# Four of eight experts with a split second product, front work moved to ScalarE

### What is the reference?

```python
# 8-expert layer (twice); x is layer-normed on entry, and normed once more inside
xn = (x - mu) * rsqrt(var + EPS) * ln_gamma + ln_beta
abel_out = gelu(xn @ abel_w + abel_b)
logits = xn @ moe_gate_w + moe_gate_b
topw, topi = top_k(logits, 2); topw = softmax(topw)
w_dense = sum(one_hot(topi, 8) * topw[..., None], axis=-2)
h = gelu(einsum('bsd,edh->ebsh', xn, ew1) + eb1[:, None, None, :])      # hidden 256
eo = einsum('ebsh,ehd->ebsd', h, ew2) + eb2[:, None, None, :]
moe_out = einsum('ebsd,bse->bsd', eo, w_dense)
for i in range(3):
    moe_out = moe_out @ expm(gens[i])
gate = sigmoid(concat([abel_out, moe_out]) @ gc_w + gc_b)
out = x + abel_out * (1 - gate) + moe_out * gate
# 32-expert layer (twice): one expert per token, hidden 32
y = relu(relu(x @ w1[e] + b1[e]) @ w2[e] + b2[e])   # e = argmax(x @ router_w.T + router_b)
```

### What does the change do?

Experts 1, 3, 5 and 7 get a split second product. Setup makes a high and a low fp32r part of their weights, and in each chunk ScalarE copies the GELU's result to a high part and VectorE subtracts it for the low part; three fp32r matmuls a block take the place of one fp32 matmul. In the 8-expert stages ScalarE instead of VectorE makes the normalised tile, the kept input, and the transposed tile with its high part. GpSimd makes the powers first in a chunk and no longer after the first addition, and it makes a shift for ScalarE's form of the normalising. Slots are renumbered. In the 32-expert stages one 128-row selection tile takes the place of two tiles, and one VectorE instruction a chunk goes. Setup loads and prepares the tables for that.

```diff
+SPLIT = (1, 3, 5, 7)
...
     rot=7, first_abel_mm=2, turn=6, logits=10, w_turn=14,
 
-    first_abel=5, abel=11, gate=10, pair=12, w_kept=15,
-
-    first_bias=4, dots_abel=2, dots_moe=7, difference=7, mix=9, keep_input=15, moments=1, normed=3, keep=4, split=6,
-    route_pair=9, route_weights=12,
-
-    power=0)
+    first_abel=5, normed=4, keep=7, gate=9, pair=12, abel=13, w_kept=15, keep_input=15,
+
+    moments=0, dots_abel=2, first_bias=4, dots_moe=7, difference=7, low=8, mix=10, route_pair=10, route_weights=12)
...
 SCALE = HEAD ** -0.5
 ROOM = 3 * TOKENS + 4 * CH
 BLOCKED = 2.0 ** 100
+OTHER, PICK_HI, PICK_LO = (slice(32 * k, 32 * k + 32) for k in range(3))
+B1_HI, B1_LO = 96, 97
...
+        self.ew2_hi, self.ew2_lo = (sb(f"ew2_{k}", [P, len(SPLIT) * HC, P], F32R) for k in ("hi", "lo"))
...
-        self.chosen_t, self.blocked_t = sb("chosen_t", [2 * E1, 2, CH], F32R), sb("blocked_t", [P, 2, CH], F32R)
+        self.chosen_t = sb("chosen_t", [P, 2, CH], F32R)
...
+                    pool.wait_ge(ew2_high, 1)
+                    nc.gpsimd.tensor_tensor(chip.ew2_lo[:].rearrange("p (a b) d -> p a (b d)", b=HC), ew2_odd, chip.ew2_hi[:].rearrange("p (a b) d -> p a (b d)", b=HC).bitcast(F32),
+                                            ALU.subtract).then_inc(ew2_low, 1)
...
+                    act.wait_ge(loaded_ew2, 16)
+                    nc.scalar.activation(chip.ew2_hi[:].rearrange("p (a b) d -> p a (b d)", b=HC), ew2_odd, ACT.Copy).then_inc(ew2_high, 1)
...
+            nc.gpsimd.tensor_scalar(chip.minus_mean[:], chip.moments[:, p, :, 0], -1.0, 0.0, ALU.mult,
+                                    ALU.add).then_inc(self.r_step, 1)
+            pool.wait_ge(self.r_step, self.r_steps * n + 4)
+            nc.gpsimd.tensor_tensor(chip.norm_shift[:, p, :], chip.minus_mean[:], chip.r_std[:, p, 1, :],
+                                    ALU.mult).then_inc(self.r_step, 1)
+            nc.gpsimd.tensor_tensor(chip.mean_r[:], chip.minus_mean[:], chip.r_std[:, p, 0, :],
                                     ALU.mult).then_inc(self.r_step, 1)
             nc.gpsimd.tensor_scalar(chip.keep_scale[:, p, :], chip.r_std[:, p, 0, :], 0.5, 1.0, ALU.mult,
                                     ALU.add).then_inc(self.r_step, 1)
-            wait_alone(pool, self.r_step, self.r_steps * n + 4, chip.sem("pool_passed"))
-            nc.gpsimd.tensor_scalar(chip.keep_shift[:, p, :], chip.mean_r[:], -0.5, 0.0, ALU.mult,
+            wait_alone(pool, self.r_step, self.r_steps * n + 6, chip.sem("pool_passed"))
+            nc.gpsimd.tensor_scalar(chip.keep_shift[:, p, :], chip.mean_r[:], 0.5, 0.0, ALU.mult,
...
+    def normed_by_scalar(self, act, c, p):
+
+        nc, chip, n = self.chip.nc, self.chip, self.base + c
+        if known(c) != 0:
+            act.wait_ge(self.turned, n)
+        wait_alone(act, self.r_step, self.r_steps * n + 5, chip.sem("act_passed"))
+        for t in range(TPC):
+            nc.scalar.activation(chip.xs[:, t, :].unsqueeze(1), chip.x[:, bass.ds(TPC * c + t, 1), :], ACT.Identity,
+                                 bias=chip.norm_shift[:, p, t:t + 1], scale=chip.r_std[:, p, 1, t:t + 1]).then_inc(
+                                     self.xs_ready, 1)
...
+    def keep_and_high_by_scalar(self, act, c, p):
+
+        nc, chip, n = self.chip.nc, self.chip, self.base + c
+        act.wait_ge(self.turned, n + 1)
+        nc.scalar.activation(chip.xt[:, p, :], self.turn_bank[:], ACT.Identity, bias=chip.cols[:, COL["beta"]],
+                             scale=chip.cols[:, COL["gamma"]]).then_inc(self.xt_ready, 1)
+        act.wait_ge(self.xt_ready, self.xt_steps * n + 1)
+        nc.scalar.activation(chip.xt_hi[:, p, :], chip.xt[:, p, :], ACT.Copy).then_inc(self.xt_ready, 1)
+
+    def low_step(self, dve, c, p):
+
+        nc, chip, n = self.chip.nc, self.chip, self.base + c
+        dve.wait_ge(self.xt_ready, self.xt_steps * n + 2)
+        nc.vector.tensor_tensor(chip.xt_lo[:, p, :], chip.xt[:, p, :], chip.xt_hi[:, p, :].bitcast(F32),
+                                ALU.subtract).then_inc(self.xt_ready, 1)
...
-        nc.vector.tensor_tensor(chip.chosen[:], across(chip.iota_row[:].unsqueeze(1), [P, TPC, 2 * E1]),
+        nc.vector.tensor_tensor(chip.chosen[:, :, OTHER], across(chip.iota_row[:, OTHER].unsqueeze(1), [P, TPC, E1]),
+                                across(chip.best_at[:, :, 0:1], [P, TPC, E1]), ALU.not_equal).then_inc(
+                                    self.route_step, 1)
+        picks = slice(PICK_HI.start, PICK_LO.stop)
+        nc.vector.tensor_tensor(chip.chosen[:, :, picks], across(chip.iota_row[:, picks].unsqueeze(1),
+                                                                 [P, TPC, 2 * E1]),
                                 across(chip.best_at[:, :, 0:1], [P, TPC, 2 * E1]), ALU.is_equal).then_inc(
                                     self.route_step, 1)
-
-    def route_last(self, dve, c, p):
-
-        nc, chip, n = self.chip.nc, self.chip, self.base + c
-        dve.wait_ge(self.rows_kept, n + 1)
-        nc.vector.tensor_scalar(chip.blocked_t[0:E1, p, :], chip.chosen_t[0:E1, p, :].bitcast(F32), -1.0, None,
-                                ALU.add).then_inc(self.blocked_made, 1)
...
             def out_product(c, e):
                 n = E0 * (base + c) + e
-                pe.wait_ge(gelu_done, HC * n + HC)
                 wait(pe, weighted_done, n - 1)
-                for j in range(HC):
-                    u = HC * e + j
-                    last = nc.tensor.matmul(chip.bank[OUT[e % 2]][:], chip.ew2[:, u, :], hid[:, u % 8, :],
-                                            start=j == 0, stop=j == HC - 1)
+                if e in SPLIT:
+                    i = HC * SPLIT.index(e)
+                    pe.wait_ge(lo_done, SPLITS * (base + c) + i + HC)
+                    k = 0
+                    for j in range(HC):
+                        for w, v in ((chip.ew2_hi, chip.hid_hi), (chip.ew2_hi, chip.hid_lo),
+                                     (chip.ew2_lo, chip.hid_hi)):
+                            last = nc.tensor.matmul(chip.bank[OUT[e % 2]][:], w[:, i + j, :], v[:, i + j, :],
+                                                    start=k == 0, stop=k == 5)
+                            k += 1
+                else:
+                    pe.wait_ge(gelu_done, HC * n + HC)
+                    for j in range(HC):
+                        u = HC * e + j
+                        last = nc.tensor.matmul(chip.bank[OUT[e % 2]][:], chip.ew2[:, u, :], hid[:, u % 8, :],
+                                                start=j == 0, stop=j == HC - 1)
                 last.then_inc(out_done, 1)
...
+            def high_parts(c, e):
+                wait(act, out_done, E0 * (base + c) + e - 7)
+                for j in range(HC):
+                    u = HC * e + j
+                    i = HC * SPLIT.index(e) + j
+                    act.wait_ge(gelu_done, U0 * (base + c) + u + 1)
+                    nc.scalar.activation(chip.hid_hi[:, i, :], hid[:, u % 8, :], ACT.Copy).then_inc(hi_done, 1)
+
+            def keep_input(c, p):
+
+                wait_alone(act, x_new, TPC * (base + c), chip.sem("act_passed"))
+                for t in range(TPC):
+                    nc.scalar.activation(kept[:, t, :].unsqueeze(1), x[:, bass.ds(TPC * c + t, 1), :], ACT.Identity,
+                                         bias=chip.keep_shift[:, p, t:t + 1],
+                                         scale=chip.keep_scale[:, p, t:t + 1]).then_inc(kept_done, 1)
...
+                if slot == AT0["keep_input"] - (3 if known(c) == NCH - 1 else 0):
+                    keep_input(c, p)
+                if f is front:
+                    if slot == AT0["normed"]:
+                        f.normed_by_scalar(act, n, q)
+                    if slot == AT0["keep"]:
+                        f.keep_and_high_by_scalar(act, n, q)
...
+                    if e in SPLIT:
+                        high_parts(c, e)
...
-            def keep_input(c, p):
-
-                wait(dve, x_new, TPC * (base + c))
-                for t in range(TPC):
-                    nc.vector.tensor_scalar(kept[:, t, :].unsqueeze(1), x[:, bass.ds(TPC * c + t, 1), :],
-                                            chip.keep_scale[:, p, t:t + 1], chip.keep_shift[:, p, t:t + 1],
-                                            ALU.mult, ALU.add).then_inc(kept_done, 1)
+            def low(c, e):
+
+                for j in range(HC):
+                    i = HC * SPLIT.index(e) + j
+                    dve.wait_ge(hi_done, SPLITS * (base + c) + i + 1)
+                    nc.vector.tensor_tensor(chip.hid_lo[:, i, :], hid[:, (HC * e + j) % 8, :],
+                                            chip.hid_hi[:, i, :].bitcast(F32), ALU.subtract).then_inc(lo_done, 1)
...
                         f.moments_step(dve, n, q)
-                    if slot == AT0["normed"]:
+                    if slot == AT0["normed"] and f is not front:
```

(101 more changed lines are left out.)

7 lines of the change are left out of this document (removed).

### What did one profiled run look like?

The page is one execution under the profiler, slowest core; times in us unless marked ns, Lnnn a source line. Parts: engine busy times, 40 slices in busy tenths (PEclk is TensorE's granted clock), DMA queues, the critical chain, the costliest instruction groups (busy, mean ns, idle before and its releaser), DMA issues. The chain is left out here.

```text
span 954.5 us, 14576 instructions
## 1 busy us (share of the span) xinstructions
PE 859.2 (90%) x3803; PEld 601.7 (63%) x3803; DVE 674.7 (71%) x2291; ACT 367.2 (38%) x611; POOL 280.9 (29%) x343
## 2 busy tenths in 40 slices
PE   3889999999996886999999999799999777799998
PEld 3776656556564665665565666477777437677776
DVE  4966767767667796477676777677777694768784
ACT  1224443444442452434444434233333357133333
POOL 3514344444333242244443443210101344110000
PEclk9999999999997898999999999999999998999999
DMA  7022022222120000222210222000000000000001
GB/s 255 25 90 87 27 67 89 89 89 64 34 80 3 1 0 1 89 89 89 90 63 29 85 89 90 0 1 1 0 0 0 0 1 1 1 12 11 22 11 34
DMA packets 25613, 43.15 MB, mean 45 GB/s; under 512 B 2721, under 2 KB 7265, under 8 KB 25314
## 3 DMA queue, kind: packets, MB, share of 16 engines
q1 hardware_dynamic: 25570, 42.64, 13.9%
HBM read 40.20 MB, written 2.36 MB: 45 GB/s over the span
## 5 line engine op out<-in xcount | busy, mean ns | idle before, releaser
L902 ACT ACTIVATE room<-bank,cols 128x512 f32<-128x512 f32 x256 | 171.7, 687 | 202.8 <-PE bank L824 201.8
L834 PE MATMUL bank<-room,ew 128*128 128x512 f32 x512 | 240.2, 593 | 0.0
L1085 POOL TENSOR_TENSOR room<-room 128x512 f32<-128x512 f32 x108 | 138.2, 1279 | 264.7 <-DVE room L950 264.7
L824 PE MATMUL bank<-xt_hi,ew_hi 128*128 128x512 f32 x256 | 146.4, 572 | 1.7 <-PEq L1314 1.1
L834 PEld LDWEIGHTS bank<-room,ew 128*128 128x128 f32 x512 | 93.6, 190 | 70.6 <-issue 63.1
L950 DVE SCALAR_TENSOR_TENSOR room<-bank,cols,room 128x512 f32<-128x512 f32 x128 | 95.4, 746 | 47.1 <-PE bank L834 45.1
L1229 DVE SCALAR_TENSOR_TENSOR hid_lo<-bank,hid_hi 128x512 fp32r<-128x512 f32 x128 | 86.7, 687 | 52.9 <-ACT hid_hi L1201 52.0
L1201 ACT ACTIVATE hid_hi<-bank 128x512 fp32r<-128x512 f32 x128 | 76.3, 596 | 115.7 <-PE bank L1144 114.4
L824 PE MATMUL bank<-xt_hi,ew_lo 128*128 128x512 f32 x256 | 102.4, 400 | 0.0
L824 PE MATMUL bank<-xt_lo,ew_hi 128*128 128x512 f32 x256 | 101.9, 398 | 0.0
L512 DVE TENSOR_SCALAR xs<-x,moments,r_std 128x128 f32 (+1 forms) x192 | 78.3, 468 | 30.5 <-POOL keep_shift L502 25.7
(11 more groups left out here) (220 smaller groups left out, 1363.5 us busy)
## 6 DMA issues: line engine op xcount, KB each, us to landing
room<-w_rows_dram SPq DMA_DIRECT2D x128, 256.0 KB, 4.5
out<-x SPq DMA_DIRECT2D x8, 256.0 KB, 2.3
room<-in_ew SPq DMA_DIRECT2D x1, 1024.0 KB
ew<-in_ew SPq DMA_DIRECT2D x1, 1024.0 KB, 4.8
room<-in_w SPq DMA_DIRECT2D x2, 512.0 KB
mats<-in_mats SPq DMA_DIRECT2D x1, 596.0 KB, 5.3
rows<-in_rows SPq DMA_DIRECT2D x1, 340.5 KB, 4.0
w_rows_dram<-w_rows SPq DMA_DIRECT2D x16, 16.0 KB
```

The lines of the kernel that those rows point to most:

```text
L824: last = nc.tensor.matmul(chip.bank[H[u % 4]][:], w[:, u, :], v[:, p, :], start=k == 0, stop=k == 2)
L834: last = nc.tensor.matmul(chip.bank[OUT[e % 2]][:], chip.ew2[:, u, :], hid[:, u % 8, :], start=j == 0, stop=j == HC - 1)
L902: nc.scalar.activation(hid[:, u % 8, :], chip.bank[H[u % 4]][:], ACT.Gelu, bias=chip.cols[:, COL["eb1"]][:, u:u + 1]).then_inc(gelu_done, 1)
L1085: nc.gpsimd.tensor_tensor(moe[:, p, :], moe[:, p, :], weighted[:, e % 2, :], ALU.add).then_inc(moe_added, 1)
```

### What were the times without the change?

| | busy us | share | instructions |
|---|---|---|---|
| TensorE matmul (PE) | 859.2 | 90% | 3803 |
| TensorE weight load (PEld) | 601.7 | 63% | 3803 |
| VectorE (DVE) | 674.7 | 71% | 2291 |
| ScalarE (ACT) | 367.2 | 38% | 611 |
| GpSimd (POOL) | 280.9 | 29% | 343 |
| GELU of a hidden block, L902, 128x512 | 171.7 | | 256, 687 ns each |

### What was predicted before the run?

TensorE was taken to set the pace in the two 8-expert stages. 961.2 - 20 (split products) - 7 (shorter waits) + 5 (late low parts) = 939 us, 930 to 951 in 8 of 10 cases; faster 0.90.

### Faster or slower?

The edit cost 1.7% of the run time.

The changed kernel takes 978.36 us (median of 4 runs, 974.4 to 979.82), against 961.01 us before on the same chip. The ratio is 1.0173 (95% interval 1.014 to 1.0205): 1.7% slower, where 2.3% faster was forecast. The profiled execution took 977.16 us.

A forecast was written before the change was run, and what follows sets the result against it.

The forecast's parts named there:

- TensorE's saving: In the 8-expert stages, six fp32r matmuls replace the plain second product: 0.32 us per split expert, 20 us in all.
- The gain from the front work: 8-expert stages: TensorE's waits for normalised tile (0.46 us) and routing weights (0.56) shrink by half, 7 us over some 14 chunks.
- VectorE's load, called "level": Per 8-expert chunk, VectorE gets eight subtractions of about 0.69 us but loses four 0.59 us instructions and the copies.
- The chain that I did price: GELU, copy and subtraction, about 3.5 us, must fit between hidden layer and second product, about 4.5 us; charged 5 us.
- the way to the other side: ScalarE and VectorE miss the second product by about 0.8 us, 64 times: 51 us, ending near 985; slower given 0.07.
- the full clock: In the two 8-expert stages TensorE was taken as busy 38.5 of 40 us at full granted clock.
- held by the squarings: Setup is held by the chain of squarings, so the change there gives about nothing.

### Why was the prediction wrong?

**TensorE's saving was right.** Six fp32r matmuls instead of the plain fp32 product take 1.40 instead of 1.72 us per split expert, 20 us in all 64. With GpSimd's additions cut to 16 columns a chunk falls from 27.63 us (same kernel, no expert split) to 26.35, which is the four times 0.32 us.

**The gain from the front work was right in kind and too small in size.** I had put 7 us on shorter waits for the normalised tile and the routing weights. With the split alone taken back the kernel took 948.1 us against 960.4 before on the same chip, 12 us less, though its setup had grown by 3.7 us. A chunk fell from 29.03 to 27.63 us; both waits, 1.0 us a chunk together, were gone.

**The step that failed is VectorE's load, called "level", with the low-part subtractions priced at 0.69 us.** That price came from an instruction of the same form that ran while GpSimd was idle. In its new place the low-part subtraction takes 1103 ns in the mean: it reads two tiles from SBUF, and it starts when the weighing ahead of it ends, which is also what releases GpSimd's addition of 1.28 us. For experts 3, 5 and 7 the first of two subtractions takes 0.68 us and the second 1.76. In numbers, 128 times (1103 - 692) ns is 53 us more of VectorE's time than forecast. As an amount of work the load was level: with the additions cut to 16 columns VectorE was busy 19.5 us in a chunk, against 20.7 before the change (28.64 of 40 us, in a chunk of 28.9). And the additions take 19 us more than before (157.3 against 138.2).

**What this did to the end, and the main cause.** VectorE's instructions stand in one order: for expert 5 the routing of the next chunk, then the two low parts, then the weights of the routing, for which TensorE waits. That wait grew from 0.56 to 2.04 us a chunk, 26.5 us in all against 7.6, and behind 8 of the 12 waits of 2 us TensorE's granted clock fell to half for three to four us, and the six whole chunks behind such a fall took 30.4 to 30.7 us instead of 28.9. The main cause of the slower time is this hold-up between VectorE and GpSimd. With the subtraction's first input taken from PSUM, and nothing else changed in the instructions or their order, the subtraction took 681 ns, the additions 1295, the wait fell to 0.37 us, and the kernel took 934.9 us, 0.9759 of the kernel before instead of 1.0173. The Trainium skill, page "SBUF — State Buffer", section "SBUF: two separate sides", says that VectorE and GpSimd share a pair of ports as an exclusive lock for a whole instruction, also where a VectorE instruction has two SBUF inputs and GpSimd's reads SBUF. The trace agrees: the subtractions with two SBUF inputs last up to 1783 ns, and of 124 with one input in PSUM none over 683 ns.

**The chain that I did price was not the one that broke.** I charged 5 us for low parts that miss their second product, and named that as the way to the other side, at 985 us. TensorE waited 3.0 us in all for low parts. That the 985 lies near the measured 978 is chance. The place of the loss was the step behind them. With expert 6 split instead of 5, so that the low parts stand behind the routing weights, the kernel took 959.2 us: 0.9996 of the kernel before, although the subtractions were as long as ever (1111 ns). The wait for the routing weights was 0.85 us and was not gone.

**The clock is the smaller part.** I had counted on the full clock throughout. With eight matmuls of no use put into TensorE's wait the granted clock stayed at 1.00 in the chunks and the kernel took 970.9 instead of 978.4 us (1.0117 of the kernel before instead of 1.0173). That is a net gain of 5 to 7.5 us; the added matmuls themselves cost 4.2 us in the first chunks of the two stages, so the clock is worth some 10 to 12 us (an estimate from these figures), against the 24 us of the twelve waits of 2 us themselves.

**Setup was not held by the squarings alone.** I took it to be free of the change, at nothing. The first transposes of the routing weights start 4.6 us later. Of these, 2.9 us are there when the first chunk is normalised (42.70 us, before the change 39.82). Of the four VectorE instructions that do it, two now take 2.38 us each, as long as one of GpSimd's large subtractions beside them (2.34 and 2.35), where before the change one did; and GpSimd has one more such subtraction. The other 1.75 us come behind it. TensorE's squaring products had to wait longer there, and the next twelve ran at half clock. Before the change and after it (start, us, idle before), with the window around the second:

```profile
40.22 1.60 PE L427 MATMUL bank<-room 128*128 128x128 f32 x12 [2.79 <-DVE room L387]
43.11 2.93 PE L436 MATMUL bank<-room 128*128 128x128 f32 x12 [5.01 <-DVE room L398]
41.50:48.00 6.50, 4.89 (x23) 4.90 (x24) 4.53 (x10) 0.00 (x0) 3.73 (x3) 0.50 0.00 1
```

With the one subtraction moved behind the others GpSimd's row of work stayed as long, and nothing was gained: 978.3 us.

**Left open.** Behind the last weights transposes of the second 8-expert stage the changed kernel takes 384.8 us, against 376.6 before. The 5.0 us of that up to the first product of the 32-expert stage go with the hold-up: with the subtraction reading PSUM this stretch takes 40.8 us, against 46.2 in the changed kernel and 41.2 before. How they divide between waits and clock was not separated. The 2.1 us between the two 32-expert stages do not: with the large subtraction of setup moved, and the hold-up in place, that stretch takes 77.7 us, as before the change. The new selection tile of the 32-expert stages was not tried alone; their chunks take 15.98 us instead of 15.93.

### What carries over to other kernels?

Before giving an in-order engine new instructions, look at what the engines beside it do at the same moment: a duration that was read while they were idle is a lower bound. Here a pair of VectorE subtractions with two SBUF inputs, next to a GpSimd addition that the same event releases, was held up in 49 of 64 places. Let one input come from PSUM, or move one of the two. (The run with PSUM reads a bank that holds something else and leaves the low parts out; it shows what the hold-up costs, and a way to have the GELU's result in PSUM was not tried.) And price not only the new work's own deadline but what stands behind it in that engine's order.

### What was not expected of the hardware?

The collision looks like a queue and not like sharing: the first of two subtractions keeps its 0.68 us, the second takes 1.76, and GpSimd's addition between them 1.57 instead of 1.28. The hold-up isn't bound to two SBUF inputs either: in setup two of VectorE's four normalising instructions, which read one tile of x and scalars, took 2.38 us instead of 0.33 beside GpSimd subtractions of 2.34 and 2.35 us. A standstill of TensorE of 2.04 us was followed by a lower granted clock in some chunks (145 to 151 us, above) and not in others: behind the same wait of 2.03 us up to 206.91 us the clock stayed at 1.00, and that chunk took 28.89 us, where its two predecessors took 30.4.
